# Joins of the blockwise inverses moved between the dense products of a head's last two chunks, and a sum of squares moved one chunk later

**Profiler page.** The page is one execution under the profiler, slowest core; times in us unless marked ns, Lnnn a source line. Parts: engine busy times, 40 slices in busy tenths (PEclk is TensorE's granted clock), DMA queues, the critical chain, the costliest instruction groups (busy, mean ns, idle before and its releaser), DMA issues. The chain is left out here.

```text
span 3724.7 us, 52734 instructions
## 1 busy us (share of the span) xinstructions
PE 2984.3 (80%) x18654; PEld 2088.3 (56%) x18654; DVE 1945.2 (52%) x3978; ACT 1345.6 (36%) x2601; POOL 1404.2 (38%) x3211
## 2 busy tenths in 40 slices
PE   6778565688888888888888888888888888887687
PEld 3444442566666666666666666666666666666333
DVE  5454543455555555555555555555555555553323
ACT  4332322333333344434443333433433334433211
POOL 0110212444444444444444444544454444443100
PEclk8778776799999999999999999999999999998889
DMA  1110002222232232322332233222233222221000
GB/s 42 40 30 10 24 14 37 51 46 57 47 59 48 58 53 46 52 46 51 50 61 46 53 53 52 46 52 49 57 51 60 48 50 52 46 52 35 1 24 23
DMA packets 377392, 164.50 MB, mean 44 GB/s; under 512 B 278016, under 2 KB 360832, under 8 KB 376704
## 3 DMA queue, kind: packets, MB, share of 16 engines
q1 hardware_dynamic: 377216, 161.80, 23.4%
HBM read 134.75 MB, written 19.66 MB: 41 GB/s over the span
## 5 line engine op out<-in xcount | busy, mean ns | idle before, releaser
L1088 PE MATMUL psum<-x,d_w 128*128 128x512 f32 x1024 | 507.2, 626 | 112.9 <-DVE d_cv L1367 51.8
L1285 ACT ACTIVATE d_Und<-psum,d_sc 128x128 f32<-128x128 f32 x512 | 159.9, 363 | 799.8 <-PE psum L1159 799.5
L1052 POOL TENSOR_TENSOR d_prod<-d_inv,d_blk 128x126 f32<-128x126 f32 (+22 forms) x992 | 349.5, 352 | 119.0 <-DMA d_blk<-blocks 43.7
L1056 POOL TENSOR_TENSOR d_inv<-d_inv,d_prod 128x126 f32<-128x126 f32 (+22 forms) x992 | 364.2, 367 | 77.8
L1097 PE MATMUL psum<-d_wz,x 128*128 128x256 f32 x1024 | 306.9, 428 | 90.6 <-PEq L66 90.6
L1088 PEld LDWEIGHTS psum<-x,d_w 128*128 128x128 f32 x1024 | 187.8, 198 | 294.3 <-issue 164.8
L1432 DVE SCALAR_TENSOR_TENSOR d_S<-d_S,d_mine,psum 128x128 f32<-128x128 f32 x384 | 116.1, 344 | 397.1 <-PE psum L1175 397.1
L1159 PE MATMUL psum<-d_rest,d_TT 128*128 128x128 f32 x896 | 180.1, 331 | 175.3 <-DVE d_rest L1416 172.3
L997 POOL COPY d_taps<-d_taps_all 128x16 f32 (+1 forms) x32 | 6.3, 196 | 785.8 <-issue 394.2
L1159 PEld LDWEIGHTS psum<-d_rest,d_TT 128*128 128x128 f32 x896 | 139.3, 219 | 272.9 <-DVE d_rest L1416 258.4
L1274 ACT ACTIVATE d_z<-psum 128x256 f32<-128x256 f32 x256 | 97.8, 382 | 504.2 <-PE psum L1097 504.2
(11 more groups left out here) (290 smaller groups left out, 6182.7 us busy)
## 6 DMA issues: line engine op xcount, KB each, us to landing
d_G<-rows SPq DMA_DIRECT2D x32, 1024.0 KB, 13.8
d_qe<-rows SPq DMA_DIRECT2D x32, 1024.0 KB, 12.3
d_blk<-blocks SPq DMA_DIRECT2D x64, 256.0 KB, 3.8
d_w<-in_w_heads SPq DMA_DIRECT2D x17, 512.0 KB, 3.5
d_inv<-seed SPq DMA_DIRECT2D x32, 256.0 KB, 12.5
blocks<-d_E SPq DMA_DIRECT2D x128, 64.0 KB, 2.1
solved<-d_inv SPq DMA_DIRECT2D x64, 128.0 KB, 2.9
d_TTc<-solved SPq DMA_DIRECT2D x128, 64.0 KB, 2.3
```

The source lines that it names most:

```text
L1052: pool.tensor_tensor(prod, T[:, 0:m, j:j + 1].to_broadcast([P, m, w]), mid(A[:, j, j + 1:], m), ALU.mult).then_inc(solve_step, 1)
L1056: pool.tensor_tensor(T[:, 0:m, j + 1:], T[:, 0:m, j + 1:], prod, ALU.add).then_inc(solve_step, 1)
L1088: mm = pe.matmul(wide[:, j * W:(j + 1) * W], t.w[:, kt, w * P:(w + 1) * P], x[:, kt, b * L + j * W:b * L + (j + 1) * W], start=kt == 0, st ...
L1285: ins = act.activation(t.Und[:, p, r * P:(r + 1) * P], banks[3][:, r * P:(r + 1) * P], ACT.Copy, scale=sc(b)[:, 2, c, r:r + 1])
```

**Old kernel.**

| | before |
|---|---|
| time, median of 3 runs | 3738.08 us (3730.32 to 3738.94) |
| time of the profiled execution | 3726.74 us |
| span of the profile | 3724.7 us |
| TensorE busy (matmuls) | 2984.3 us, 80% |
| VectorE busy | 1945.2 us, 52% |
| ScalarE busy | 1345.6 us, 36% |
| GpSimd busy | 1404.2 us, 38% |
| mean granted clock of TensorE | 0.887 of full speed |

**Task.**

```
mixed = silu(causal_conv4(hidden @ W_qkv)); z = hidden @ W_z
q, k, v = split(mixed); q, k = l2norm(q), l2norm(k)
beta = sigmoid(hidden @ W_b); g = -exp(A_log) * softplus(hidden @ W_a + dt_bias)
# per chunk, with gj = cumsum(g) inside the chunk and decay[l,m] = exp(gj[l]-gj[m]) for l >= m
attn = -(beta*k) k^T * decay, strictly lower triangular
T    = inverse of (1 - attn)              # the reference finds it row by row
v_corr = T (beta*v);  k_cd = T (beta*k*exp(gj))
# scan over the chunks, with the state st of one head
v_new = v_corr - k_cd st
out   = exp(gj) * (q st) + (q k^T * decay) v_new
st    = st * exp(gj[last]) + (k * exp(gj[last]-gj))^T v_new
# after the scan
y = out * silu(z);  y = norm_w * y * rsqrt(mean(y*y) + eps);  result += y @ W_out
```

**Change tried.** Four orders change; no arithmetic does. (1) The sum of squares of `y` over the first four chunks (`rms` and `guess` on VectorE) goes from the end of chunk 4 to the end of chunk 5. (2) In chunk 6, VectorE's transposes of `TTc` (with their wait for `back_in`), TensorE's `x32` products and ScalarE's copy of them go from the end of the chunk into its middle, ahead of the state's update. (3) In chunk 7, `y32` goes ahead of the chunk's other products, the projection `o0` between the products of the scan, and `o1` between the `x64` and the `t64` products; VectorE's copies follow. (4) In VectorE's order the convolution's last tap goes behind the copies of `t64`. The banks are handed out in the new order.

```diff
@@ -889,6 +889,8 @@
 
     names = []
     for c in range(NC):
+        if c == 6 and follow:
+            names.append("x32")
         if scan:
             if c == 0:
                 names.append("z0")
@@ -899,9 +901,9 @@
                   2: (["vt2", "vt3"] if follow else []) + (["pyt0", "pyt1"] if past else []),
                   3: ["po0", "po1"] if past else [],
                   4: ["kt0", "kt1"] if follow else [],
-                  6: (["yt0", "yt1"] if scan else []) + (["x32"] if follow else []),
-                  7: (["y32"] if follow else []) + (["o0", "o1"] if scan else [])
-                  + (["x64a", "x64b", "t64a", "t64b"] if follow else [])}.get(c, [])
+                  6: (["yt0", "yt1"] if scan else []),
+                  7: (["y32"] if follow else []) + (["o0"] if scan else []) + (["x64a", "x64b"] if follow else [])
+                  + (["o1"] if scan else []) + (["t64a", "t64b"] if follow else [])}.get(c, [])
     at = {n: i for i, n in enumerate(names)}
     spare = lambda n: banks[6 + at[n] % 2]
     pair = lambda bank: bank[:, 0:R * P]
@@ -1147,6 +1149,18 @@
                 if follow and c == 3:
                     pe.wait_ge(PT_ready, 1)
                     gram(1, t.cq[:, :])
+                if follow and c == 7:
+                    out = take("y32")
+                    moved(pe, "x32")
+                    for g in (0, 2):
+                        lo, hi = slice(g * S32, (g + 1) * S32), slice((g + 1) * S32, (g + 2) * S32)
+                        for u in range(U):
+                            if g == 0:
+                                pe.matmul(out[hi, u * S32:(u + 1) * S32], t.TTc[hi, u, :], t.X32[hi, u, :],
+                                          start=True, stop=True)
+                            mm = pe.matmul(out[lo, u * S32:(u + 1) * S32], t.X32[hi, u, :], t.TTc[hi, u, :],
+                                           start=True, stop=True)
+                    mm.then_inc(spare_ready, 1)
                 if conv and c and c % 2 == 0:
                     piece(c // 2, 0)
                     piece(c // 2, 1)
@@ -1164,6 +1178,19 @@
                         for r in range(R):
                             pe.matmul(banks[4][:, r * P:(r + 1) * P], qe(b)[:, c, r, :], t.S[:, r, :],
                                       start=r == 0, stop=False)
+                if follow and c == 6:
+                    out = take("x32")
+                    pe.wait_ge(turned, 1)
+                    for g in (0, 2):
+                        lo, hi = slice(g * S32, (g + 1) * S32), slice((g + 1) * S32, (g + 2) * S32)
+                        for u in range(U):
+                            mm = pe.matmul(out[hi, u * S32:(u + 1) * S32], units(t.E[:, :, :, :])[lo, u, hi],
+                                           t.Tc[lo, u, 0:S32], start=True, stop=True)
+                    mm.then_inc(spare_ready, 1)
+                if scan and c == 7:
+                    moved(pe, "yt0")
+                    moved(pe, "yt1")
+                    project("o0", 0)
                 if follow and c == 0:
                     pe.wait_ge(silu_done, 1)
                     gram(0, key(o))
@@ -1210,32 +1237,6 @@
                     pe.wait_ge(y_normed, first + 1)
                     for i in range(2):
                         turn_y(f"yt{i}", 0, i)
-                if follow and c == 6:
-                    out = take("x32")
-                    pe.wait_ge(turned, 1)
-                    for g in (0, 2):
-                        lo, hi = slice(g * S32, (g + 1) * S32), slice((g + 1) * S32, (g + 2) * S32)
-                        for u in range(U):
-                            mm = pe.matmul(out[hi, u * S32:(u + 1) * S32], units(t.E[:, :, :, :])[lo, u, hi],
-                                           t.Tc[lo, u, 0:S32], start=True, stop=True)
-                    mm.then_inc(spare_ready, 1)
-                if follow and c == 7:
-                    out = take("y32")
-                    moved(pe, "x32")
-                    for g in (0, 2):
-                        lo, hi = slice(g * S32, (g + 1) * S32), slice((g + 1) * S32, (g + 2) * S32)
-                        for u in range(U):
-                            if g == 0:
-                                pe.matmul(out[hi, u * S32:(u + 1) * S32], t.TTc[hi, u, :], t.X32[hi, u, :],
-                                          start=True, stop=True)
-                            mm = pe.matmul(out[lo, u * S32:(u + 1) * S32], t.X32[hi, u, :], t.TTc[hi, u, :],
-                                           start=True, stop=True)
-                    mm.then_inc(spare_ready, 1)
-                if scan and c == 7:
-                    moved(pe, "yt0")
-                    moved(pe, "yt1")
-                    for i in range(KT):
-                        project(f"o{i}", i)
                 if follow and c == 7:
                     lo, hi = slice(0, 64), slice(64, 128)
                     pe.wait_ge(y_moved, 1)
@@ -1245,6 +1246,9 @@
                             mm = pe.matmul(out[hi, u * 64:(u + 1) * 64], units(t.E[:, :, :, :])[lo, 8 * i + u, hi],
                                            t.Tc[lo, 8 * i + u, :], start=True, stop=True)
                         mm.then_inc(spare_ready, 1)
+                if scan and c == 7:
+                    project("o1", 1)
+                if follow and c == 7:
                     moved(pe, "y32")
                     for i, name in enumerate(("t64a", "t64b")):
                         out = take(name)
@@ -1286,6 +1290,13 @@
                                              scale=sc(b)[:, 2, c, r:r + 1])
                     ins.then_inc(decayed, 1)
                     act.activation(t.Un[:, p, :], pair(banks[3]), ACT.Copy).then_inc(news_moved, 1)
+                if follow and c == 6:
+                    act.wait_ge(spare_ready, at["x32"] + 1)
+                    for g in (1, 3):
+                        rows = slice(g * S32, (g + 1) * S32)
+                        ins = act.activation(t.X32[rows, :, :], spare("x32")[rows, :].rearrange("p (u i) -> p u i", i=S32),
+                                             ACT.Copy)
+                    ins.then_inc(given("x32"), 1)
                 if follow and c == 0:
                     act.wait_ge(silu_done, 1)
                     act.activation(t.E[:, 0:4, :, :].rearrange("p c r l -> p (c r l)"), key(o), ACT.Square).then_inc(squared, 1)
@@ -1333,13 +1344,6 @@
                     act.wait_ge(y_summed, first + 1)
                     for i in range(2):
                         move_yT(f"yt{i}", i)
-                if follow and c == 6:
-                    act.wait_ge(spare_ready, at["x32"] + 1)
-                    for g in (1, 3):
-                        rows = slice(g * S32, (g + 1) * S32)
-                        ins = act.activation(t.X32[rows, :, :], spare("x32")[rows, :].rearrange("p (u i) -> p u i", i=S32),
-                                             ACT.Copy)
-                    ins.then_inc(given("x32"), 1)
                 if conv and c == 7:
                     act.wait_ge(ngc_ready, 1)
                     act.wait_ge(masked, 2)
@@ -1421,6 +1425,18 @@
                     weigh(1, 1, t.E, E_ready)
                 if follow and c == 2:
                     weigh(0, 0, PT(o), PT_ready)
+                if follow and c == 6:
+                    dve.wait_ge(back_in, 16 * 2 * NB32)
+                    for q, at_col in ((0, 0), (1, S32), (2, 0)):
+                        rows = slice(q * S32, (q + 1) * S32)
+                        ins = dve.transpose(t.Tc[rows, :, at_col:at_col + S32], t.TTc[rows, :, :])
+                    ins.then_inc(turned, 1)
+                if follow and c == 7:
+                    dve.wait_ge(spare_ready, at["y32"] + 1)
+                    grid = spare("y32").rearrange("p (u i) -> p u i", i=S32)
+                    dve.tensor_copy(t.Tc[32:64, :, 0:S32], grid[32:64]).then_inc(y_moved, 1)
+                    dve.tensor_copy(TT(o)[0:32, :, 32:64], grid[0:32])
+                    dve.tensor_copy(TT(o)[64:96, :, 96:128], grid[64:96]).then_inc(given("y32"), 1)
                 if conv and c % 2:
                     tap(c // 2, 1)
                 if scan:
@@ -1479,34 +1495,23 @@
                 if past and c == 3:
                     for i in range(KT):
                         add(f"po{i}", i, o * L + W)
-                if scan and c == 4:
+                if scan and c == 5:
                     rms(first + 1, t.var[:, :])
                     dve.wait_ge(var_ready, first + 1)
                     guess(t.rstd[:, :], t.var[:, :]).then_inc(guessed, 1)
-                if follow and c == 6:
-                    dve.wait_ge(back_in, 16 * 2 * NB32)
-                    for q, at_col in ((0, 0), (1, S32), (2, 0)):
-                        rows = slice(q * S32, (q + 1) * S32)
-                        ins = dve.transpose(t.Tc[rows, :, at_col:at_col + S32], t.TTc[rows, :, :])
-                    ins.then_inc(turned, 1)
-                if follow and c == 7:
```

(14 more changed lines are left out.)

**Predicted.** TensorE's program order was taken to bound the slot, with GpSimd's solve and its DRAM trip close behind. A slot end at 1683.3 against 1679.0 us, less a neighbour's slack, gave +2.6 us for 31 slots, +80 us: 3818 us, range 3720 to 3890.

**After the run.** Slower: a run takes 4.2% more time than it did.

The changed kernel takes 3890.97 us (median of 4 runs, 3883.32 to 3895.9) against 3736.55 us before (4 runs): 4.2% slower, ratio 1.0417 with a 95% interval of 1.0404 to 1.0429. That is 154.4 us, or 4.98 us for each of the 31 slots that hold both a scan and the joins of the next pair. The two profiled executions lie 167.5 us apart, a little more than the medians.

What follows compares the result with a forecast made beforehand.

Steps and rivals of the forecast that it cites:

- The later sum removes a wait of about 4 us, but the gain does not reach the end.: Chunks 4 and 5: summing one chunk later saves about 4 us a slot, but idle time moves to chunk 6.
- The data are back at a time that TensorE doesn't set, 62.7 us after the slot's start.: Chunk 6: GpSimd sets when solved blocks are sent; data arrive at 1656.3 us, so TensorE idles about 5 to 6 us.
- x32 takes 2.1 us.: Chunk 6, behind transposes that end at 1658.4 us: x32 takes 2.1 us and ends at 1660.5 us.
- Behind x32 some 16 us of products, 3 us of low clock, 2 us of waits for banks, and 2 us for the last copy and tap.: From x32's end to the slot's end: these terms end the slot at 1683.3 us, against 1679.0 us before.
- +2.6 us for each of 31 slots, 3818 us.: Whole kernel: each of 31 slots grows by 2.6 us, with slack in a neighbour allowed for; +80 us in all.
- The clock holds, banks wait little, and each slot ends 1.5 us earlier.: Strongest other way, at the slot's end: 1.5 us less a slot, 3692 us; a faster kernel was given chance 0.2.

**Why the prediction was wrong on the size and right on the direction.**

**The cause of the loss.** In the new order the solved 32x32 blocks are transposed by VectorE and joined by TensorE (the products called x32) in the middle of chunk 6, the last chunk but one of a slot, at a place that both engines reach some 6 us before GpSimd's solved blocks are back from their trip through DRAM. Both VectorE and TensorE stand still there, and about 4.7 us of products that used to fill this time (half of a convolution's products, the state's update, the outputs, the next gate and the turns of y, from 1655.25 to 1660.0 us in a slot of the kernel before) now come behind x32 and lengthen the slot. From the end of x32 to the end of t64, the last products of the joins, TensorE took 20.8 us instead of 15.4 (means of 18 and 19 slots). Of these some 5.5 us more, 4.7 us are those products, and an estimated 1.1 us is the clock, which stood at its lower level for 6.1 us of that stretch instead of 3.8; idle time fell by 0.3 us. With the data made to come early, by a solve cut from 31 to 19 steps (which leaves the inverses incomplete) and the 1 MB load of the tile G issued behind the solved blocks, the same changed order took 3641.3 us instead of 3891.0 us, while the old order with the same edits took 3726.5 us against 3736.2 us: the order costs only while the data are late, and with early data it is 85 us faster than the old one. The chunk 6 part alone, put into the kernel before, took 3846.2 us and so cost 108 of the 154 us; with that part alone put back, the changed kernel took 3772.7 us, still 35 us more than before.

**"The later sum removes a wait of about 4 us, but the gain does not reach the end."** Right. TensorE's idle time ahead of the rest's products fell by 125 us over the program, and its idle time ahead of x32 rose by 182 us. With the join back at the chunk's end (3772.7 us) the gain was stopped at the same place: VectorE, which came earlier, waited 70.6 us for the same data over the program.

**"The data are back at a time that TensorE doesn't set, 62.7 us after the slot's start."** Right as a mechanism, 1 us too early: after the change the transposes start 63.8 us after the slot's start. The slot now starts slower. The tap that moved behind the copies of t64 ends the slot, TensorE idles 3.6 us across the barrier instead of 2.9 us (means of some 20 slots), and all of 19 slots began with a gate (the first products with W_z) at low clock, 2.04 to 2.07 us for its four products, where before they took 1.10 us in 6 of 20 slots, as in the row that follows.

```profile
1680.57 1.10 PE L1097 MATMUL psum<-d_wz,x 128*128 128x256 f32 x4 [2.28 <-PEq L66]
```

The blocks that the slot's first products lead to go out to GpSimd 22.0 us after the slot's start instead of 21.1 us, and the solved ones are issued at 54.0 instead of 53.1 us. The prediction counted the tap but not what the longer pause does to the next slot. The pause goes with the tap and the new order of chunk 7: with the chunk 6 part put back it was still 3.6 us, and with the chunk 6 part alone in the kernel before, 2.9 us. In the trace the tap is what ends last; its part of the 35 us was not measured by itself.

**"x32 takes 2.1 us."** This term was mis-sized: it takes 3.4 us, in each of 18 slots. The prediction saw 6 us of idle time ahead of x32 and charged low clock only to what comes behind, but x32 is the first thing that runs at the lower level (granted clock 0.51 over the 7.6 us from its start). In each of these slots the clock fell while TensorE waited, 2.0 to 4.7 us ahead of x32.

**"Behind x32 some 16 us of products, 3 us of low clock, 2 us of waits for banks, and 2 us for the last copy and tap."** The sum came out right: from the end of x32 to the end of t64 were 20.8 us, where it gave 21, and VectorE ended 1.9 us after that. That is in part luck. Low clock cost 3.0 us as forecast (an estimate, half of the 6.1 us at the lower level), but TensorE's idle time in the stretch, waits for banks included, was 0.7 us instead of 2, which leaves 17.1 us of products at full clock instead of 16.

**"+2.6 us for each of 31 slots, 3818 us."** This step failed, by its two missing terms: 1.0 us for the later arrival and 1.3 us for x32 at low clock make 2.3 us a slot. Over 31 slots that is 71 us, and the measured time lies 73 us above the forecast, just past the range's upper end of 3890 us. That the two fit so closely is luck too: the 2.6 us were worked out in one slot, with an allowance for its neighbour.

**"The clock holds, banks wait little, and each slot ends 1.5 us earlier."** This other way out did not come about. TensorE did wait little for banks (0.7 us of idle time behind x32), but the granted clock behind the idle stretch was 0.51 in one slot, and the slots took 93.9 us instead of 88.3 (means).

The Trainium skill, in its page "TensorE: Matmul & The Clock Gate", section "HAM oscillation — how this bites in real kernels", describes the pattern: a wait for a DMA between groups of products throttles TensorE, so that the next group starts cold, and this is paid at each turn. The trace agrees: behind TensorE's wait of 6.07 us for the transposes, which wait for the DMA of the solved blocks, the convolution's four products took 3.78 us instead of 1.88 us, and the mean of all 1,024 products of this kind rose from 626 to 711 ns.

**What to carry to other kernels.**

Before work is moved ahead in an engine's program order, find out when its input arrives and what sets that time; work that is put ahead of its input turns everything behind it into late work, and a wait removed upstream then only makes the engine arrive earlier at the next one. Count as a loss the products that change sides of the fixed arrival, at the clock that is granted after the wait, the waiting products themselves included. To test such a bound, make the data come early and leave the order alone, and look in the trace whether they did come early.

**What the runs showed of the hardware that was not expected.**

**A large load ahead in the queue holds up a small store behind it.** With the solve cut short, the 2 x 128 KB of solved blocks were issued on SyncE's queue a median of 2.4 us behind the 1 MB load of G, which takes about 14 us to land. In the changed kernel they were issued some 12 us behind it. The blocks then took 12.4 us to land (median over the trace) instead of 2.9 us in the changed kernel. With G issued behind them it was 2.9 us again. The DMA issues of the run with the cut solve, and then of the one with G behind as well (KB each, median us to landing):

```profile
solved<-d_inv SPq DMA_DIRECT2D x64, 128.0 KB, 12.4
```

```profile
solved<-d_inv SPq DMA_DIRECT2D x64, 128.0 KB, 2.9
```

The Trainium skill, in "DMA: Bandwidth & Descriptors", section "Queues, rings and completion order", states that on each DMA engine the descriptors of an issuer's row are consumed in ring order; these two rows agree. In this kernel the arrival of the solved blocks has two bounds that lie close together, the solve and the load of G: with the solve alone cut, VectorE's transposes of them started only 1.1 us earlier. The load of G was not moved by itself.

**In some slots the clock also fell behind x32 with only a short wait ahead of it.** With early data, TensorE in one slot idled 0.97 us, ran the 64 products of 32x32 of x32 in 2.08 us at full clock, and then took 3.53 us for four products that take 1.88 us at full clock; it had also idled 1.86 us a little earlier. The four products took 3.2 to 3.7 us in 9 of 20 slots and 1.98 us in the other 11, and what makes the difference stays open. That run's slots need 19.9 us from the end of x32 to the end of t64 (mean), of which the lower level, 4.2 us long, costs about 2 us (an estimate, half of its length); most of what these slots take beyond the 15.4 us of the kernel before is the 4.7 us of products that stand behind x32 in the new order.
